# Convolution with combined kernels: rows of the split input laid at a pitch of 544 numbers

**Profile.** The page is one execution under the profiler, slowest core; times in us unless marked ns, Lnnn a source line. Parts: engine busy times, 40 slices in busy tenths (PEclk is TensorE's granted clock), DMA queues, the critical chain, the costliest instruction groups (busy, mean ns, idle before and its releaser), DMA issues.

```text
span 4188.5 us, 43713 instructions
## 1 busy us (share of the span) xinstructions
PE 2878.4 (69%) x12370; PEld 2320.5 (55%) x12370; DVE 2387.8 (57%) x2240; ACT 2713.9 (65%) x1825; POOL 4.5 (0%) x14
## 2 busy tenths in 40 slices
PE   1999999999999999999999999999300000000000
PEld 1888888888878888887888888888200000000000
DVE  2778888888888788788788788888200000000000
ACT  7777777777777777777777776555544444444444
POOL 0000000000000000000000000000000000000000
PEclk9999999999999999999999999999655555555555
DMA  9988888898888889889888887865899999999999
GB/s 377 315 296 292 290 295 292 278 308 291 284 302 291 295 279 304 294 274 308 294 294 287 296 294 256 278 215 202 365 427 429 430 428 429 430 427 430 428 428 415
DMA packets 318270, 1376.52 MB, mean 329 GB/s; under 512 B 53408, under 2 KB 53664, under 8 KB 205216
## 3 DMA queue, kind: packets, MB, share of 16 engines
q1 hardware_dynamic: 261792, 839.05, 57.9%
q10 hardware_dynamic: 56448, 537.14, 32.3%
HBM read 838.06 MB, written 536.87 MB: 328 GB/s over the span
## 4 chain that ended last, share of the span: by engine, by line
PE 69%; DMA 13%; another core or an unknown queue 10%; ACT 7%; SPq 1%; ACTq 0%; issue 0%; DVE 0%; DVEq 0%
PE ps L907 68%; DMA out_dram<-arena 6%; ACT arena L598 4%; DMA out_dram<-x_tile 4%; ACT x_tile L598 2%; DMA arena<-in_x_dram 2%; DMA head<-raw_conv 1%; SPq L390 1%; ACTq L605 0%; ACT arena L434 0%; DMA raw_conv<-arena 0%; PE ps L873 0%; ACT ahead L598 0%; PE ps L863 0%
## 5 line engine op out<-in xcount | busy, mean ns | idle before, releaser
L907 PE MATMUL ps<-head,w_head 128*128 128x512 f32 x4080 | 1116.1, 395 | 0.3
L907 PE MATMUL ps<-rest,w_head 128*128 128x512 f32 x4080 | 1116.1, 395 | 0.0
L907 PE MATMUL ps<-head,w_rest 128*128 128x512 f32 x4080 | 1115.3, 395 | 0.0
L690 DVE TENSOR_TENSOR rest<-x_tile,head 128x2560 fp32r<-128x2560 f32 x256 | 723.5, 2826 | 453.4 <-ACT head L451 451.9
L476 ACT ACTIVATE arena<-ps 128x1024 f32<-128x1024 f32 x512 | 520.8, 1017 | 558.0 <-PE ps L907 557.6
L907 PEld LDWEIGHTS ps<-head,w_head 128*128 128x128 f32 x4080 | 766.8, 188 | 185.2 <-issue 3.1
L907 PEld LDWEIGHTS ps<-rest,w_head 128*128 128x128 f32 x4080 | 765.4, 188 | 186.6 <-DVE rest L704 4.8
L907 PEld LDWEIGHTS ps<-head,w_rest 128*128 128x128 f32 x4080 | 767.0, 188 | 183.3 <-DVE w_rest L683 0.2
L451 ACT ACTIVATE head<-x_tile 128x2560 fp32r<-128x2560 f32 x256 | 645.3, 2521 | 181.9 <-ACT arena L476 169.2
L709 DVE BATCH_NORM_STATS2 stats<-arena 128x512 f32 (+1 forms) x1024 | 633.1, 682 | 10.6 <-ACT arena L476 2.8
L434 ACT ACTIVATE arena<-arena 128x2048 f32<-128x2048 f32 x255 | 489.0, 1918 | 27.9 <-DMA arena<-in_x_dram 22.8
(11 more groups left out here) (91 smaller groups left out, 227.0 us busy)
## 6 DMA issues: line engine op xcount, KB each, us to landing
arena<-in_x_dram SPq DMA_DIRECT2D x256, 1024.0 KB, 7.8
raw_conv<-arena ACTq DMA_DIRECT2D x256, 1024.0 KB, 5.7
x_tile<-in_x_dram SPq DMA_DIRECT2D x2040, 128.0 KB, 2.6
out_dram<-arena ACTq DMA_DIRECT2D x82, 2048.0 KB, 14.6
ahead<-raw_conv SPq DMA_DIRECT2D x30, 4096.0 KB, 69.0
out_dram<-x_tile ACTq DMA_DIRECT2D x41, 2048.0 KB, 14.6
head<-raw_conv SPq DMA_DIRECT2D x14, 4096.0 KB, 69.0
rest<-raw_conv SPq DMA_DIRECT2D x14, 4096.0 KB, 69.0
```

The costliest lines, as they stand in the source:

```text
L690: nc.vector.tensor_tensor(split_view(rest, slot), x_view(slot), split_view(head, slot).bitcast(F32), ALU.subtract).then_inc(rest_ready, 1)
L907: last = nc.tensor.matmul(ps[:, 4 * slot + bank, :], w[:, s, :], part[:, slot, 2 * bank:2 * bank + 2, at:at + X], start=(i == 0 and s == 0 ...
```

**Old kernel.**

- time, median of 3 runs (lowest to highest): 4191.51 us (4191.18 to 4192.52)
- the profiled execution: its own time, span: 4190.4 us, 4188.5 us
- TensorE matmul busy: 2878.4 us, 69% of the span
- VectorE busy, ScalarE busy: 2387.8 us (57%), 2713.9 us (65%)
- chain that ended last: matmuls of L907: 68% of the span
- idle time of TensorE before all matmuls of L907: 0.3 us

**Computes.**

```python
B, CIN, COUT, H, W, K, KS = (8, 32, 32, 512, 512, 4, 3)      # all float32
pooled = x.mean(axis=(2, 3))
att = softmax(pooled @ w_att.T + b_att, axis=1)
k_comb = einsum('bk,koiuv->boiuv', att, kernels)              # one 3x3 kernel per sample
out = conv2d(x, k_comb, stride 1, padding 'SAME')             # sample by sample
mean, var = out.mean(axis=(0, 2, 3)), out.var(axis=(0, 2, 3))
out = (out - mean) * (gamma * rsqrt(var + 1e-5)) + beta
return maximum(out, 0.0)
```

**Modification.** The numbers of even columns begin each row of `head` and `rest`, and those of odd columns follow at `ODD`. `ODD` goes from 259 to 272 numbers and the row from 518 to 544, both whole multiples of 16 numbers (64 bytes). The copies of odd window rows move the 256 numbers of each half only, in two runs per row, and no longer the padding between them.

```diff
-    ROW = 2 * (X + 3)
-    ODD = X + 3
+    LINE = 16
+    ODD = X + LINE
+    ROW = 2 * ODD
+    assert X % LINE == 0
...
+        def columns(windows):
+
+            return windows.rearrange("p w (f c) -> p w f c", f=2)[:, :, :, 0:X]
+
         def split_view(t, slot):
 
-            return t[:, slot, 0:WIN + 1:2, :].rearrange("p w (f c) -> p w f c", f=2)[:, :, :, 0:X]
+            return columns(t[:, slot, 0:WIN + 1:2, :])
...
         def upper_of_odd(t, slot):
 
-            return t[2 * CI:P, slot, 1:WIN:2, :], t[0:2 * CI, slot, 2:WIN + 1:2, :].bitcast(F32)
+            return columns(t[2 * CI:P, slot, 1:WIN:2, :]), columns(t[0:2 * CI, slot, 2:WIN + 1:2, :].bitcast(F32))
 
         def lower_of_odd(t, slot):
 
-            return t[0:2 * CI, slot, 1:WIN:2, :], t[2 * CI:P, slot, 0:WIN:2, :].bitcast(F32)
+            return columns(t[0:2 * CI, slot, 1:WIN:2, :]), columns(t[2 * CI:P, slot, 0:WIN:2, :].bitcast(F32))
```

**Predicted.** The prediction took TensorE to bound the convolution stage, with the second stage unchanged, and summed 4191.5 us less 5 us from two taps on the 64-byte grid to 4186 us; range 4108 to 4200 us in 8 of 10 cases.

**Effect.** Change in run time: -0.24%.

| | before | after |
|---|---|---|
| median of 12 runs (lowest to highest) | 4191.55 us (4190.13 to 4194.77) | 4181.52 us (4180.18 to 4184.29) |
| ratio, 95% interval | | 0.9976 (0.9967 to 0.9985) |
| span of the profiled execution | 4188.5 us | 4180.3 us |
| mean time from one matmul of the tile loop to the next | 232.93 ns | 232.09 ns |

The kernel is 10.0 us faster, 0.24%. The last line is worked out from the trace: the differences between the starts of consecutive matmuls of L907 (L913 after), 12240 of them, without the some 60 that are over 20 ns away from 234 (waits and hiccups). 12240 x 0.84 ns = 10.3 us, so the faster pace of the matmuls accounts for the whole gain.

The account below looks back on a forecast made before the run.

Parts of the forecast that it names:

- TensorE bounds the stage, and the copies lie off the path: Convolution stage: TensorE busy 699.93 of 700 us, VectorE 580, ScalarE 528; copies shortened by 24 of 2072 numbers save nothing directly.
- The strongest way to slower: Odd-row copies: runs of 256 cost 1.10 ns per number, not 0.60; VectorE binds at 12.4 us per tile; slower: 0.15.
- a cost per matmul, whatever its runs: Tile-loop matmuls: most of some 19.6 ns beyond 512 columns is fixed; about 3.6 grows with a run, at most 22 us.
- the two taps that come to lie on the grid save a quarter, 5 us: Two of four taps, half the matmuls: a quarter of the at most 22 us is expected, 5 us.
- A real gain from the grid, 22 to 80 us: Matmul reads starting on the 64-byte grid: gain of 22 to 80 us, almost as likely as no change; over 0.2% faster: 0.42.
- The reading behind the prediction: Matmul run starts: on or off the 64-byte grid; if off-grid starts caused all 19.6 ns, two taps would save 120 us.

**Why the prediction was right, and where a step of it failed.**

The main cause of the measured 10.0 us: TensorE is the bound of the convolution, and the mean time from one matmul to the next fell from 232.93 to 232.09 ns with the new layout of the rows; 12240 matmuls x 0.84 ns are 10.3 us. With the layout alone the kernel took 4183.4 us, with the cut copies alone 4191.0, beside 4191.35 before. That the places where the runs start move this pace is shown at one and the same pitch: with all starts 8 bytes further on, matmuls came every 235.68 ns and the kernel took 4223.3 us, and in a kernel that differed in the starts of the matmuls alone, the mean at a place went from 226.7 to 238.8 ns. What share of the 0.84 ns the starts have, and what share the pitch, is not shown.

- TensorE bounds the stage, and the copies lie off the path. Right. In the stretch from 1000 to 2000 us TensorE was busy for 999.8 us before and 999.9 after. Copies that skip the padding changed nothing by themselves (ratio 0.9999, 0.9990 to 1.0008).
- The strongest way to slower: the cut copies lose their rate and VectorE becomes the bound, near 4495 us. It did not come: a copy took 1223 ns after 1235.
- Most of what a matmul takes beyond its 512 columns is a cost per matmul, whatever its runs, and only 3.6 ns grow with a run. This step failed in its reading. It took the 123.4 ns between the first tile's matmuls of 256 columns, with one run each, as a steady pace. In the trace of the kernel before, two of these times are long, 222 ns after the first matmul and 179 after the seventeenth; the other thirty average 118.5 ns. That is 11.8 ns above the 106.7 of their columns, so of the 19.6 ns beyond 512 columns some 8 and not 3.6 come with the longer matmul of two runs, and the same working would have capped the gain at some 48 us instead of 22. The weight loads were busy for all 3.95 us of those first matmuls, so the 118.5 ns may be their pace, and the cost per matmul smaller still; that was not tried. No run changed the number of runs of a matmul. The start alone moved the mean by 12 ns, three times the 3.6.
- Of these 3.6 ns, the two taps that come to lie on the grid save a quarter, 5 us. This step failed in size, and a term was missing. The two taps saved 2.8 and 3.2 ns each, which is 3060 x 6.0 ns = 18 us. Against that stands a loss that the sum did not have: the tap that now starts 4 bytes behind the grid became 2.8 ns dearer, 9 us. The net is the 10 us. That the forecast of 4186 us came out only 4.5 us too high was luck: the 13 us missing on the two taps and the 9 us of loss left out went opposite ways. The range, 4108 to 4200 us, was nine times as wide as the gain.
- A real gain from the grid, 22 to 80 us, held almost as likely as no change. It did not come: the kernel gained 10.0 us. The chances for a gain over 0.2% and for a change within it were nearly equal, and the interval of the measured 0.24% (0.15 to 0.33) takes in that line.
- The reading behind the prediction was that a start either lies on the 64-byte grid or does not. The runs show otherwise. With matmuls set to start at each of sixteen places, a matmul came every 237 to 239 ns where it started 4 bytes behind any multiple of 16, and every 227 to 233 where it started 12 bytes behind or on a multiple, whether it was a multiple of 64 or not. With the change's layout and all starts moved on by 8 bytes the kernel took 4223.3 us; moved on by 44 bytes, with none on the 64-byte grid, 4186.8.

The Trainium skill, page "SBUF — State Buffer", section "Specifications (TRN2)", gives SBUF lines of 16 bytes, with a penalty for each crossing to a new line. That the dear places come back every 16 bytes agrees with it (237 to 239 ns at all four places 4 bytes behind a multiple of 16). A count of lines worked out from that page of the Trainium skill does not fit: a run of 1024 bytes touches 65 lines whether it starts 4, 8 or 12 bytes behind a multiple, and those three places cost about 238, 234 and 231 ns.

What stays open: how the prices combine. By the prices measured place by place the change would pace at (230.3 + 2 x 232.1 + 237.7) / 4 = 233.1 ns, no faster than the 232.93 before, and measured 232.1; the shift by 44 bytes would pace at 230.0 and measured 232.7. A layout with all halves on multiples of 16 but rows alternating between places within 64 (pitch 520) was slower than before, at 4197.3 us, though its starts lie within 16 bytes as the change's do. So the starts of the neighbouring matmuls, or those of the two runs of one matmul, or the pitch, or the place within more than 16 bytes, matter as well; no run took these apart. Nor was it tried why the slots differ: with all rows at the same places within 64 bytes, the tiles of one slot take 11.12 us and those of the other 11.16. In the kernel moved on by 44 bytes one tap, at the same place in both slots, took 229.3 ns in one and 237.9 in the other. The slots lie 19584 bytes apart and use different PSUM banks.

**What to carry to other kernels.**

When matmuls read shifted windows and TensorE is the bound, the start of each run is a term of its own: list the places of all taps, the worsened ones too, before counting a gain, and then measure the layout as a whole, as prices of single places did not add up (230.0 ns expected from them in one layout, 232.7 measured). The pace per tap and per slot, from the starts in the trace, shows what a busy share of 100% and one mean hide. Padding a row to a round number is no aim in itself: here a layout with rows on 64 bytes was the fastest, and the same layout with all starts moved on by 8 bytes was 1% slower.

**What the runs showed of the hardware.**

- Where only the starts of the matmuls' runs were changed, their mean pace went from 226.7 to 238.8 ns by place, with TensorE busy for 999.87 of 1000 us and the granted clock at 1.00.
- At no place did matmuls of 512 columns, each with a new weight load, come faster in the mean than every 226.7 ns. The Trainium skill, page "TensorE: Matmul & The Clock Gate", section "Wait — 56ns, not 53.3ns?", has 215.7 ns for back-to-back matmuls of that width; here the measurement decides.
- A tap that started 4 bytes behind a multiple of 16 was the dearest of its kernel in all four kernels that have one and compute the convolution from rows at a pitch of 544 or 520: 235.5 and 235.8 ns at the change's places, 235.9 at a pitch of 520, 238.5 with all starts moved on by 8 bytes.
- Longer copies on VectorE and ScalarE (1290 ns instead of 1223 each on VectorE) left the pace of the matmuls at 232.1 ns.
